# Taking the last residual step out of PSUM in three counted parts

### What does this kernel compute?

```python
def _L1_conv_ref(x, w1, b1, w2, b2):
    for _ in range(N_STEPS):          # 3
        t = jax.nn.relu(_conv(x, w1) + b1[None, :, None, None])
        x = x + H_STEP * (_conv(t, w2) + b2[None, :, None, None])
    return jax.nn.relu(x)
...
x = L2_conv1(x)                        # 3x3, then normalised, then leaky relu
```

### Which lines change?

The last step's second part (9 row pairs) is divided into 6 and 3 pairs, each with a count of its own, on both engines; the edge pair goes with the last. The chunks of L886 wait for count 1, 2 and 3 of the step, two chunks for each. GpSimd waits for one count more.

```diff
+LAST_X = [(0, 0, X_SPLIT[3]), (1, X_SPLIT[3], 6), (1, X_SPLIT[3] + 6, PAIRS - X_SPLIT[3] - 6)]
...
-        def new_x(h, next_row, first, n, bank):
+        def new_x(h, next_row, first, n, bank, at=0):
 
             dst = (x_next if next_row else x_main)(h, first, n)
-            return dst, pairs(psum[MAIN[h], bank, 0:n * SIDE])
+            return dst, pairs(psum[MAIN[h], bank, at * SIDE:(at + n) * SIDE])
+
+        def last_x(h, k):
+
+            half, first, n = LAST_X[k]
+            chunk, total = two_chunks(X_SPLIT[STEPS], PAIRS)[half]
+            at = span(h, first, n, PAIRS).start - span(h, chunk, total, PAIRS).start
+            moves = [new_x(h, next_row, first, n, SUM_BANKS[half], at) for next_row in (False, True)]
+            if k == len(LAST_X) - 1:
+                moves.append(edge_x(1 - h, total, SUM_BANKS[half]))
+            return half, moves
...
-            pool.wait_ge(S["x_act"], 2 * STEPS)
-            pool.wait_ge(S["x_dve"], 2 * STEPS)
+            pool.wait_ge(S["x_act"], 2 * STEPS + 1)
+            pool.wait_ge(S["x_dve"], 2 * STEPS + 1)
...
-                x_wait(L1_CHUNK + 2 * STEPS + (k >= 2))
+                x_wait(L1_CHUNK + 2 * STEPS + k // 2)
...
-                last = step == STEPS - 1
+                if step == STEPS - 1:
+                    for k in range(len(LAST_X)):
+                        half, moves = last_x(1, k)
+                        dve.wait_ge(S["l1_c2"], 2 * step + half + 1)
+                        for dst, src in moves:
+                            op = nc.vector.tensor_scalar(dst, src, 1.0 / STEPS, 0.0, ALU.mult, ALU.max)
+                        op.then_inc(S["x_dve"], 1)
+                    break
...
+                if step == STEPS - 1:
+                    for k in range(len(LAST_X)):
+                        half, moves = last_x(0, k)
+                        act.wait_ge(S["l1_c2"], 2 * step + half + 1)
+                        for dst, src in moves:
+                            op = nc.scalar.activation(dst, src, ACT.Relu, scale=1.0 / STEPS)
+                        op.then_inc(S["x_act"], 1)
+                    break
```

More of the change, by code:

```diff
@@ L1376, in _ @@
                     for dst, src in moves:
[L1377 to L1380, removed]
+                        op = nc.vector.tensor_scalar(dst, src, 1.0 / STEPS, None, ALU.mult)
                     op.then_inc(S["x_dve"], 1)
@@ L1742, in _ @@
                     for dst, src in moves:
-                        op = nc.scalar.activation(dst, src, ACT.Relu if step == STEPS - 1 else ACT.Identity,
-                                                  scale=1.0 / STEPS)
+                        op = nc.scalar.activation(dst, src, ACT.Identity, scale=1.0 / STEPS)
                     op.then_inc(S["x_act"], 1)
```

### What did one profiled run look like?

The page is one execution under the profiler, slowest core; times in us unless marked ns, Lnnn a source line. Parts: engine busy times, 40 slices in busy tenths (PEclk is TensorE's granted clock), DMA queues, the critical chain, the costliest instruction groups (busy, mean ns, idle before and its releaser), DMA issues.

```text
span 136.5 us, 3853 instructions; the slowest of 8 cores (135.6 to 136.5 us)
## 1 busy us (share of the span) xinstructions
PE 125.4 (92%) x1638; PEld 73.5 (54%) x1639; DVE 88.3 (65%) x215; ACT 72.8 (53%) x151; POOL 32.9 (24%) x50
## 2 busy tenths in 40 slices
PE   6986798999999999999998989999898999899980
PEld 4743585667545444544437875663376564355530
DVE  6489913176830375786856562977886964979951
ACT  4777950067766869685844063621303934786400
POOL 8818910000000000000003885000692005320000
PEclk9999999999999999999999999999999999999997
DMA  4798200009265000000000000000000000404001
GB/s 118 132 256 273 86 5 5 0 5 156 84 171 194 0 0 5 0 0 0 0 5 0 5 0 0 5 0 0 0 5 0 2 5 0 114 9 122 0 5 59
DMA packets 3840, 6.23 MB, mean 46 GB/s; under 512 B 752, under 2 KB 2608, under 8 KB 3824
## 3 DMA queue, kind: packets, MB, share of 16 engines
q1 hardware_dynamic: 3600, 5.58, 15.4%
q0 software_dynamic: 192, 0.40, 1.1%
q10 hardware_dynamic: 32, 0.01, 0.0%
HBM read 4.98 MB, written 0.20 MB: 38 GB/s over the span
## 4 chain that ended last, share of the span: by engine, by line
PE 81%; DVE 12%; ACT 2%; issue 2%; DVEq 0%
PE psum L783 25%; PE psum L1052 8%; PE psum L602 5%; PE psum L590 5%; PE psum L937 3%; PE psum L793 3%; PE psum L1008 3%; PE psum L886 2%; PE psum L718 2%; PE psum L1144 2%; PE psum L1097 2%; PE psum L919 2%; PE psum L1037 2%; PE psum L1060 2%; PE psum L1041 2%
## 5 line engine op out<-in xcount | busy, mean ns | idle before, releaser
L783 PE MATMUL psum<-keys_and_wv_then_pairs,w_w 128*64 128x392 f32 (+4 forms) x144 | 25.5, 506 | 0.3 <-ACT keys_and_wv_then_pairs L1729 0.2
L535 POOL TENSOR_SCALAR map_c<-keys_and_wv_then_pairs,vectors 32x392 f32<-32x392 f32 (+1 forms) x8 | 6.7, 837 | 57.1 <-DVE keys_and_wv_then_pairs L1378 56.4
L783 PEld LDWEIGHTS psum<-keys_and_wv_then_pairs,w_w 128*64 128x64 f32 x144 | 11.6, 135 | 13.8 <-issue 10.8
L602 PE MATMUL psum<-idle_zeros 128*128 128x256 bf16 x76 | 13.2, 298 | 1.0 <-DVE table_warmer L1209 1.0
L1052 PE MATMUL psum<-reached,act_tables 128*32 128x392 f16 (+2 forms) x288 | 12.8, 306 | 0.5 <-DVE reached L1513 0.4
L1364 DVE TENSOR_SCALAR keys_and_wv_then_pairs<-psum,vectors 64x392 f32<-64x392 f32 (+5 forms) x15 | 8.2, 548 | 2.3 <-PE psum L783 2.1
L1052 PEld LDWEIGHTS psum<-reached,act_tables 128*32 128x32 f16 x288 | 6.5, 96 | 5.8 <-DVE reached L1513 2.3
L783 PE MATMUL psum<-keys_and_wv_then_pairs,w_dw 128*64 128x280 f32 (+1 forms) x72 | 9.3, 397 | 0.0
L1729 ACT ACTIVATE keys_and_wv_then_pairs<-psum,vectors 64x392 f32<-64x392 f32 (+5 forms) x15 | 7.8, 518 | 2.9 <-PE psum L783 2.7
L602 PEld LDWEIGHTS psum<-idle_zeros 128*128 128x128 bf16 x76 | 7.0, 107 | 4.1 <-issue 1.9
L1743 ACT ACTIVATE keys_and_wv_then_pairs<-psum 64x392 f32<-64x392 f32 (+5 forms) x15 | 6.5, 434 | 4.4 <-PE psum L783 4.2
(11 more groups left out here) (213 smaller groups left out, 248.3 us busy)
## 6 DMA issues: line engine op xcount, KB each, us to landing
w_l<-pack_l SPq DMA_DIRECT2D x1, 768.0 KB, 5.1
w_dw<-pack_dw SPq DMA_DIRECT2D x2, 256.0 KB, 6.3
w_gate<-pack_gate SPq DMA_DIRECT2D x1, 464.0 KB, 8.3
x_parity<-xp SPq DMA_DIRECT2D x1, 392.0 KB, 5.9
near_products<-xq SPq DMA_DIRECT2D x1, 392.0 KB, 7.7
weighted<-argument SPq DMA_DIRECT2D x4, 98.0 KB, 3.0
weighted<-argument POOLq DMA_DIRECT2D x4, 98.0 KB, 3.0
w_w<-pack_w SPq DMA_DIRECT2D x2, 192.0 KB, 4.2
```

The source lines that it names most:

```text
L535: nc.gpsimd.tensor_scalar(inner(PC, r0, nr)[at:at + 32], src[:, first:first + nr, 1 + q:1 + q + SIDE - 1:2], V[lanes, VCOL["vb"]:VCOL["vb" ...
L602: nc.tensor.matmul(psum[:, bk, 0:IDLE], zeros[:, 0:128], zeros[:, :], start=True, stop=True)
L783: mm = nc.tensor.matmul(psum[MAIN[h], bk, 0:n * SIDE], w[:, x, h, :], maps[h][:, span(h, first, n, entries), x:x + SIDE], start=(x == 0 an ...
```

### What were the times without the change?

| what | value |
|---|---|
| time, median of 3 | 139.47 us (139.09 to 139.55) |
| the profiled execution | 138.81 us, span 136.5 us |
| spans of the eight cores | 135.6 to 136.5 us |
| granted TensorE clock, by core | 0.993 to 1.000 |
| TensorE matmul busy | 125.4 us, 92% of the span |
| VectorE busy | 88.3 us, 65% |
| ScalarE busy | 72.8 us, 53% |
| GpSimd busy | 32.9 us, 24% |
| idle time of TensorE before the third chunk of L886 | 0.39 us |

### Faster or slower?

Change in run time: -0.30%.

The changed kernel took 138.94 us (median of 22 runs, 138.35 to 139.55), the kernel before 139.36 us on the same chips (22 runs). One of these 22 was a slow execution of 154.96 us, which the ratio leaves out. The ratio is 0.9970 with a 95% interval of 0.9957 to 0.9982, so the gain is 0.42 us, between 0.25 and 0.60: small, but clear of zero.

The account below looks back on a forecast made before the run. The prediction took TensorE to set the time around the change, waiting on VectorE's PSUM moves. Removing the 0.39 us wait, with additions costing nothing, gave 139.47 - 0.39 = 139.08 us; predicted 139.1 us, range 138.75 to 139.6.

Parts of the forecast that it names:

- a margin that it counted on: Convolution's middle chunks: VectorE's count seen at about 73.31 us, 0.2 us before TensorE has finished the first chunks at 73.51.
- That the wait lies on the path and goes away: Convolution: TensorE's wait for VectorE's PSUM moves, 73.51 to 73.90 us, is on the chain of waits and disappears.
- The size of the wait, "-0.39 us": Before the convolution's middle chunks: TensorE's idle time of 0.39 us is removed, so the kernel gains 0.39 us.
- Statistics and last count later, at no price: Last count at 74.07 us and first BN statistics each 0.3 us later; TensorE wants the count at about 75.4, no wait.
- GpSimd's later copies are harmless, "the gain should reach the end": GpSimd's copies start 0.3 us later and end near 81.6 us; their sums are wanted much later, so no cost.
- The sum: Whole kernel: 139.47 - 0.39 = 139.08 us, 0.28% less; chances faster 0.42, same 0.50.
- The forecast way to end slower: GpSimd's later copies push its weight scaling and additions onto the path, extra instructions delay VectorE: 139.8 us; chance of slower 0.08.

### Why was the prediction right, and where it was off?

The kernel got 0.42 us faster (139.36 to 138.94 us, ratio 0.9957 to 0.9982) because TensorE no longer stands before the middle chunks of the convolution until VectorE has moved the whole second part out of PSUM. That took 0.56 us from the convolution stretch (5.16 to 4.60 us, first matmul to the first behind it). With the moves divided in the same way but the middle chunks waiting for the last count, the stretch took 5.53 us and the kernel was 0.32% slower than before. The forecast was 0.39 us and 139.1 us; two terms of its sum missed, with opposite signs, and a margin that it counted on was not there.

- **That the wait lies on the path and goes away**: right, on all eight cores, but with no margin. It was forecast that the two moves for the middle chunks would be seen 1.28 us after the first matmul (73.31 us), 0.2 us before TensorE was done with the first chunks. The time of the count was right: the middle chunks begin at 1.29 us, 0.15 us after the end of VectorE's second move, the same distance as where TensorE visibly stood (73.76 to 73.90 us in the kernel before is 0.14). The margin was wrong: in an unbroken stream TensorE wants the next matmul at about 1.27 us, not at 1.48, where the last one is shown to end. That six row pairs were just few enough is in part luck, and at VectorE's 1.02 ns for one more column (456 ns at 280, 685 at 504) a seventh pair in both moves would cost about 0.11 us, an estimate.
- **The size of the wait, "-0.39 us"**: too small; it was worth 0.56. The idle time in the profile runs from the modelled end of the last matmul before the stop to the first one after it. But in an unbroken stream the next matmul begins before that end. In the kernel before, the first chunks were shown busy for 1.48 us; in the changed kernel the middle begins at 1.29 us, and once it has begun the stretch takes nearly as long as before (4.60 less 1.29 gives 3.31, 5.16 less 1.87 gives 3.29). The difference comes on top of the idle time at every stop here: shown idle 0.39, 0.77 and 0.08 us in three kernels, cost 0.56, 0.93 and 0.24 us, 0.16 to 0.17 more. The last of these is the kernel with ScalarE's moves left undivided. The Trainium skill has this in "TensorE: Matmul & The Clock Gate", section "Step-by-step: what each phase is for": the drain of one matmul overlaps the filling of the next, which an isolated one cannot hide. The three pairs of numbers agree with that; since the shown end of the last matmul is a model and lies at the same 1.45 to 1.48 us in all of them, they do not show that the 0.17 us is the drain.
- **Statistics and last count later, at no price**: right. VectorE's five moves took 1.99 us (1.62 before, 0.37 more where 0.3 was forecast), three statistics instructions then followed without a pause, and the fourth waited for TensorE again for 0.61 us.
- **GpSimd's later copies are harmless, "the gain should reach the end"**: wrong. That was judged by when their result is wanted, and that was right, but not by what else they hold up. The mask stretch grew from 3.17 to 3.34 us. VectorE's first map_b instruction began 0.13 us after the start of a GpSimd copy and took 0.64 us instead of 0.28, and the mask convolution's second chunk waited for it. With GpSimd's copies moved to a time when that engine was idle, the instruction took 0.28 us, the stretch 3.17 us, and the kernel was 0.62% faster than before (0.40 to 0.83); the same move in the kernel before left the mask stretch at 3.17 us and the time within the noise (ratio 1.0005, 0.9980 to 1.0029).
- **The sum**: 0.56 + 0.03 - 0.17 = 0.42 us against 0.39 forecast. The closeness is luck, a cancellation of two errors of 0.17 us each, not a measure of the model. The forecast way to end slower, through GpSimd's later work, was the right engine but with a wrong mechanism: it is not the result that comes late, it is VectorE that is held up in the meantime, at 0.17 and not 0.7 us.

### What carries over to other kernels?

A stop of TensorE between two groups of small matmuls is worth more than the idle time shown, here by 0.16 to 0.17 us in three kernels; take the distance between starts, not the idle column. For the same reason a stream that shows no idle time can still be held by a count: look at how long after the producer's end the next weight load starts, and at its lead over its matmul. A consumer should be given the count of what it needs, and where two engines fill one tensor the slower of the two sets the start: with ScalarE's moves left undivided the convolution took 4.84 us instead of 4.60. When one change shifts two engines against each other, look not only at who waits for whom but at which instructions will now start side by side: a VectorE instruction with two SBUF inputs that starts behind a GpSimd instruction can double in length, and background work of GpSimd belongs where VectorE has no such instruction on the path.

### What did the runs show of the hardware?

VectorE was held up only in the first part of a GpSimd instruction. If the two lengthened instructions ran for their usual time once free, they were let go at 81.39 + 0.64 - 0.28 = 81.75 us and 83.15 + 0.91 - 0.45 = 83.61 us, both 0.49 us after the GpSimd instruction had begun (81.26 and 83.12). GpSimd's own instruction went on: the second is shown as 1.59 us long. In the kernel before, the same VectorE instruction began 1.17 us into that same GpSimd instruction (82.52 against 81.35), 0.43 us before its end, and took its usual 0.45 us; in the changed kernel the second map_b instruction began 1.02 us into the copy (82.28 against 81.26) and took 0.24 us, as before.

One case does not fit as it stands. In the kernel with ScalarE's moves undivided:

```profile
79.93 1.48 POOL L546 TENSOR_SCALAR map_c<-keys_and_wv_then_pairs,vectors 32x392 f32<-32x392 f32 x1
...
80.50 0.36 DVE L1423 SCALAR_TENSOR_TENSOR map_b<-plain_a 128x112 f32<-128x112 f32 x1
```

Here the instruction began 0.57 us into the copy and still took 0.36 us instead of 0.28, so it was let go 0.65 us after the copy had begun. But that copy ran beside VectorE's scaling of the mask weights and took 1.48 us, where the three long copies before it took 1.30 to 1.32. If it got going 0.17 us late for that, VectorE was let go 0.48 us after that point, as in the other cases; no run shows the two apart. GpSimd was held up too: in the changed kernel the short copy beside the same scaling took 0.59 us instead of 0.35.

The lengthened VectorE instructions have two inputs in SBUF (map_b's reads plain_a twice), and the GpSimd ones read SBUF. The Trainium skill says in "SBUF — State Buffer", section "Who interferes with whom", that a VectorE instruction with two SBUF inputs contends with a GpSimd instruction that reads SBUF, and, of VectorE's two-port modes, that whoever issues first gets the shared pair for the whole instruction. The trace agrees with the pair and the order; it differs from the whole instruction in the length, 0.49 us of recorded spans of 1.3 to 1.6 us. GpSimd's recorded spans are rough, but its next instruction started only after them.

The hand-over to TensorE, from the end of the last move to the first matmul, took 0.04 us from ScalarE (73.69 to 73.73, in the kernel with its moves undivided) and 0.14 us from VectorE (73.76 to 73.90 in the kernel before). It was seen with one wait of ScalarE alone, and TensorE waits for ScalarE's count first and for VectorE's behind it, so the order of the waits may make the difference and not the engine.
